# Second attention of a four-layer kernel: output projection as plain fp32 matmuls from single copies, with a new table of places

## The chip, the cores and the metric

The kernel runs on one core of a Trainium2 chip. The metric is the device time of one execution in microseconds (us), the median of three runs: 1369.23 us before the change (1368.45 to 1369.78). The engines are named as in the profile: PE is TensorE's matmul, PEld its weight load, DVE is VectorE, ACT is ScalarE, POOL is GpSimd, SP is SyncE.

## What is computed

Four residual layers over `x` of 4 batches, 512 tokens and 256 features, each on a layer norm of `x`: an attention with biases, a mixing layer, a second attention with low-rank queries and keys and a rotary part, and the mixing layer again. The change is in the second attention, whose end in the reference is:

```python
    attn = jax.nn.softmax(scores, axis=-1)
    out = jnp.einsum('bhnm,bhmd->bhnd', attn, v)
    out = out.transpose(0, 2, 1, 3).reshape(b, n, HEADS * VDIM)
    return out @ Wout            # 16 heads x 128 -> 256
```

## The kernel before

All engines walk through one list of steps, `STEPS`, made by `plan()`; each engine's block has a branch for the steps in which it takes part, and issues its instructions in the list's order. Nothing is reordered on an engine. Semaphores (`Tally`) order the engines against each other: `expect` counts an event in, `next` tells it, `after` waits for it.

The second attention has 64 units, one for each batch and head, and 32 pairs of heads. A unit has four groups `i` of 128 queries; group `i` sees 128(i+1) keys. Its steps are: `b_query` (PE), `b_cos` (DVE), `b_q_sum` (POOL), `b_high` (ACT copies to the reduced format fp32r) and `b_low` (DVE makes the remainder) for the queries; then for each group `b_scores` (PE), `b_max` (DVE), `b_exp` (ACT), `b_inverse` (DVE), `b_scale` (POOL, for group 0 ACT), `b_turnp` (PE transposes the probabilities) and `b_pt` (ACT copies them out of PSUM). A pair has `b_swap` (PE) with `b_swap_sin` (DVE) for the rotary part, `b_values` (PE: probabilities by the 64 latent features of each head, plain fp32, line 1075), and the output projection. Once for each batch come `b_norm` (DVE), `b_turn`, `b_latent`, `b_keys` (DVE adds the rotary part to the keys, ACT copies them, DVE makes the remainder, twice), and `b_ct` (PE transposes the latent, behind the last remainder of the keys; line 1028).

The places: each step of the second attention is put at a number on a common axis, and the list is sorted by it (line 266). A unit is 4 long, a pair 8. `SLOT` (line 81) holds the offset of each kind of step from the start of its group, unit, pair or batch. It has no time in it; it only sets the order on each engine.

The output projection: `Wout` is multiplied into the value weights before the second attention starts, in four `b_weights` steps that stand inside the first mixing layer. For each, ACT copies the product from PSUM to `N_hi` (fp32r) and DVE makes the remainder `N_lo` (line 1626). In the attention, `b_values` leaves 128 x 512 in a PSUM bank; ACT copies it to `U_hi` (fp32r, line 1333, step `b_u_hi`), DVE makes `U_lo` (line 1691, step `b_u_lo`), and `b_out` (line 1078) multiplies in three passes of fp32r matmuls (`three_pass`, lines 828 to 830), in two halves of two tiles each. `b_x` (DVE, line 1704) adds each half to `X`.

```python
                    q.wait_ge(*u_low.after(p))                       # b_out, for each half of a pair
                    for tt in range(2):
                        cols = slice((2 * half + tt) * P, (2 * half + tt + 1) * P)
                        last = three_pass(bank[kb][:, tt * DM:(tt + 1) * DM], U_hi[:, p % 2, cols],
                                          U_lo[:, p % 2, cols], N_hi[:, hp, :], N_lo[:, hp, :], True, True)
```

PSUM: `b_scores` takes banks 0 to 2 in turn, `b_turnp` banks 3 and 4, and every other step of the stage banks 5 to 7 in turn (`acc()`); a bank is free again once the copy or addition that `take` names has been made. For `b_values` that is `U_lo`.

Of the kernel before, what the change touches and what calls it, by code (L numbers as in the profile page):

```python
# [7 lines left out]
F32R = mybir.dt.float32r  # L8
# [116 lines left out]
def plan():  # L125
# [120 lines left out]
    for p in range(PAIRS_B):  # L246
        t = 8 * p
        for part in ("swap", "swap_sin", "values", "u_hi", "u_lo"):
# [29 lines left out]
def hybrid_program(nc, x, wa, ba, bo, ident, mask_tri, wqa, wqb_t, wqb_pe, wqb_sw, wkva, wkvbk_t, wkvbv_t,  # L278
                   wout_b, rope_tab, conv_w, wmix, wv_t, router, wmix_out, rot_tab, out):
    top = ExitStack()  # L280
    with top:
# [48 lines left out]
        Wsw = al("b_Wsw", [P, HEADS // 2, P], F32R)  # L330
        N_hi, N_lo = (al(f"b_{n}", [P, HEADS // 2, DM], F32R) for n in ("Nh", "Nl"))
        Wc_hi, Wc_lo = (al(f"b_{n}", [P, KT, 4, P], F32R) for n in ("Wch", "Wcl"))
# [43 lines left out]
        PT = al("b_PT", [P, 4, TPB, SEQ])  # L376
        U_hi, U_lo = (al(f"b_{n}", [P, 2, SEQ], F32R) for n in ("Uh", "Ul"))
        b_negmax, b_rowsum, b_rinv = (al(f"b_{n}", [P, 8, TPB]) for n in ("negmax", "rowsum", "rinv"))
# [52 lines left out]
        def tally(name):  # L431
# [36 lines left out]
            tally(n) for n in ("m_y_turned", "m_y_high", "m_y_low", "m_out_made", "m_x_added"))  # L468
        absorbed, abs_kept, pool_split, v_absorbed, n_high, n_low = (
            tally(n) for n in ("b_absorbed", "b_abs_kept", "b_w_steps", "b_v_absorbed", "b_n_high", "b_n_low"))  # L470
        bxn_made, bxn_turned, bxt_high, bxt_low, lat_made, qa_high, lat_kept = (
# [6 lines left out]
                               "b_q_low"))  # L478
        b_turned, b_pt, b_valued, u_high, u_low, bo_made, bx_added = (
            tally(n) for n in ("b_p_turned", "b_pt_kept", "b_valued", "b_u_high", "b_u_low", "b_o_made",  # L480
                               "b_x_added"))
# [20 lines left out]
        for at, (step, *k) in enumerate(STEPS):  # L502
# [161 lines left out]
            elif step == "b_weights":  # L664
# [5 lines left out]
                take((step, *k, 0), 0, abs_kept, *k)  # L670
                take((step, *k, 1), 1, n_low, *k)
                for t in (absorbed, abs_kept, v_absorbed, n_high, n_low):
                    t.expect(*k)
# [5 lines left out]
            elif step == "b_turn":  # L679
                take((step, *k), acc(), bxt_low, *k)  # L680
                for t in (bxn_turned, bxt_high, bxt_low):
                    t.expect(*k)
            elif step == "b_latent":
                take((step, *k), acc(), lat_kept, *k)
                lat_made.expect(*k)
                lat_kept.expect(*k)
                if k[1] == 0:
                    qa_high.expect(k[0])
            elif step == "b_keys":
                for t in (keys_added, kc_high, kc_low):  # L690
                    t.expect(*k)
            elif step == "b_ct":
                take((step, *k), acc(), ct_kept, *k)
                ct_turned.expect(*k)
                ct_kept.expect(*k)
            elif step == "b_swap":
                take((step, *k), acc(), swap_kept, *k)
                swap_made.expect(*k)
            elif step == "b_swap_sin":
                swap_kept.expect(*k)  # L700
            elif step == "b_query":
                take((step, *k), acc(), q_cos, *k)
                q_made.expect(*k)
            elif step == "b_cos":
                q_cos.expect(*k)
            elif step == "b_q_sum":
                q_sum.expect(*k)
            elif step == "b_high":
                bq_high.expect(*k)
            elif step == "b_low":  # L710
                bq_low.expect(*k)
            elif step == "b_turnp":
                take((step, *k), ring("t", (3, 4)), b_pt, *k)
                b_turned.expect(*k)
            elif step == "b_pt":
                b_pt.expect(*k)
            elif step == "b_values":
                take((step, *k), acc(), u_low, *k)
                b_valued.expect(*k)
            elif step == "b_u_hi":  # L720
                u_high.expect(*k)
            elif step == "b_u_lo":
                u_low.expect(*k)
# [17 lines left out]
        def _(e):  # L741
# [36 lines left out]
            for step, *k in STEPS:  # L778
# [22 lines left out]
                elif step == "b_begin":  # L801
                    q.wait_ge(*m_x_added.after(0, 3, 1))
                    q.wait_ge(*n_low.after(3))
                    q.wait_ge(*pool_split.after(3, 2))
# [13 lines left out]
        def _(e):  # L818
# [33 lines left out]
            for step, *k in STEPS:  # L852
# [152 lines left out]
                elif step == "b_begin":  # L1005
                    q.wait_ge(*m_x_added.after(0, 3, 1))
                    q.wait_ge(*aggregated.after("m", 0, 3))
                    q.wait_ge(*n_low.after(3))
                    q.wait_ge(*pool_split.after(3, 2))
# [84 lines left out]
        def _(e):  # L1094
# [5 lines left out]
            for at, (step, *k) in enumerate(STEPS):  # L1100
# [170 lines left out]
                elif step == "b_weights":  # L1271
# [5 lines left out]
                    for par in range(2):  # L1277
# [4 lines left out]
                    q.wait_ge(*v_absorbed.after(r))  # L1282
                    copy(N_hi[:, 2 * r:2 * r + 2, :],
                         bank[kb][:, :].rearrange("p (a d) -> p a d", a=2)).then_inc(n_high.next(r), 1)
                elif step == "b_begin":
                    q.wait_ge(*m_x_added.after(0, 3, 1))
                    q.wait_ge(*aggregated.after("m", 0, 3))
                    q.wait_ge(*n_low.after(3))
                    q.wait_ge(*pool_split.after(3, 2))
# [35 lines left out]
                elif step == "b_pt":  # L1325
                    n, i = k
                    kb = bank_of[("b_turnp", n, i)][0]
                    if n >= 4:
# [3 lines left out]
                         bank[kb][:, 0:P * (i + 1)].rearrange("p (j q) -> p j q", q=P)).then_inc(b_pt.next(n, i), 1)  # L1332
                elif step == "b_u_hi":
                    (p,) = k
# [12 lines left out]
        def _(e):  # L1347
# [25 lines left out]
            for at, (step, *k) in enumerate(STEPS):  # L1373
# [241 lines left out]
                elif step == "m_out":  # L1615
# [10 lines left out]
                elif step == "b_weights":  # L1626
                    (r,) = k
                    kb, pair = bank_of[(step, r, 1)][0], slice(2 * r, 2 * r + 2)
                    q.wait_ge(*n_high.after(r))
                    remainder(N_lo[:, pair, :], bank[kb][:, :].rearrange("p (a d) -> p a d", a=2),  # L1630
                              N_hi[:, pair, :]).then_inc(n_low.next(r), 1)
                elif step == "b_begin":
                    q.wait_ge(*m_x_added.after(0, 3, 1))
                    q.wait_ge(*n_low.after(3))
                    q.wait_ge(*pool_split.after(3, 2))
# [51 lines left out]
                elif step == "b_low":  # L1687
                    (n,) = k
                    q.wait_ge(*bq_high.after(n))
                    remainder(BQ_lo[:, n % 3, :], qr[:, n % 3, :], BQ_hi[:, n % 3, :]).then_inc(bq_low.next(n), 1)  # L1690
                elif step == "b_u_lo":
                    (p,) = k
                    kb = bank_of[("b_values", p)][0]
# [20 lines left out]
        def _(e):  # L1714
# [15 lines left out]
            for step, *k in STEPS:  # L1730
# [120 lines left out]
                elif step == "b_begin":  # L1851
                    q.wait_ge(*m_x_added.after(0, 3, 1))
                    q.wait_ge(*n_low.after(3))
                    q.wait_ge(*pool_split.after(3, 2))
# [87 lines left out]
```

## Time and profile before

| | us |
|---|---|
| median of three runs (lowest, highest) | 1369.23 (1368.45, 1369.78) |
| the profiled execution | 1370.44 |
| its span, first to last instruction | 1368.6 |
| of the span: first attention | about 0 to 717 |
| first mixing layer | about 717 to 830 |
| second attention | about 830 to 1259 |
| second mixing layer | about 1259 to 1369 |

Over the span PE is busy 1240.7 us (91%), DVE 980.4 (72%), ACT 875.7 (64%), POOL 683.3 (50%). The mean granted clock of TensorE is 0.956 of full speed; 1.0 is 2.4 GHz and 0.5 is 1.2 GHz. Matmuls are pipelined, so one that shows 0.28 us may be followed by the next 0.12 us later: what an instruction costs TensorE is read from the distance of starts.

### The profile page before, as it was taken

To read this page: it belongs to the slowest core of one execution; us is meant where nothing else is said; L and a number is where in the kernel's file an instruction comes from. 1 tells how busy PE (TensorE), PEld (TensorE's weight loads), DVE (VectorE), ACT (ScalarE), POOL (GpSimd) and SP (SyncE) were. 2 spreads that over 40 slices of the span, in tenths; PEclk is the share of its full clock that TensorE was granted. 3 is DMA by queue.
4 is the path that set the end of the run, shared out by engine and by line. 5 is a ranking of instruction groups with operands and counts; after the bars stand their busy time and mean duration, and the time that the engine had idled before them with its cause. 6 is when DMAs were issued, how large, how long until landed. Compare 5 with 4: busy or idle time off the path is not lost.

```text
span 1368.6 us, 23437 instructions
## 1 busy us (share of the span) xinstructions
PE 1240.7 (91%) x8000; PEld 1091.6 (80%) x8000; DVE 980.4 (72%) x2884; ACT 875.7 (64%) x2451; POOL 683.3 (50%) x704
## 2 busy tenths in 40 slices
PE   5899999999999999999957765999999999996785
PEld 3789999999999999999857754678878878885784
DVE  5676666666666666666755994778887878885696
ACT  3666666666666666666654531868878868776661
POOL 1734435243352534423437671657657657784453
PEclk9999999999999999999989887999999999999897
DMA  4000000000000000100020121000000000000001
GB/s 141 1 31 1 32 1 21 12 1 32 1 32 1 1 31 1 32 1 2 1 70 20 30 67 54 1 1 1 1 1 1 1 1 2 1 1 1 1 16 47
DMA packets 16631, 23.88 MB, mean 17 GB/s; under 512 B 5888, under 2 KB 13440, under 8 KB 15616
## 3 DMA queue, kind: packets, MB, share of 16 engines
q1 hardware_dynamic: 16512, 22.37, 5.1%
q8 instruction: 65, 1.06, 0.3%
q14 instruction: 54, 0.44, 0.1%
HBM read 20.27 MB, written 2.10 MB: 16 GB/s over the span
## 4 chain that ended last, share of the span: by engine, by line
PE 70%; DVE 16%; ACT 7%; POOL 4%; issue 2%; DMA 0%; POOLq 0%; DVEq 0%; ACTq 0%
PE bank L828 17%; PE bank L829 17%; PE bank L830 17%; PE bank L839 9%; PE bank L1075 5%; DVE m_oo L1593 2%; DVE stats L1352 1%; PE bank L834 1%; DVE bank L1430 1%; ACT a_probs L1150 1%; DVE OP_lo L1364 1%; PE bank L1044 1%; PE bank L912 1%; PE bank L890 1%; PE bank L1045 1%
## 5 line engine op out<-in xcount | busy, mean ns | idle before, releaser
L1759 POOL TENSOR_TENSOR a_probs<-a_probs,a_rinv 128x128 f32<-128x128 f32 (+3 forms) x256 | 184.4, 721 | 396.3 <-DVE a_rinv L1437 396.2
L1430 DVE CUSTOM_DVE_ANT_0 bank<-bank,mask 128x128 f32<-128x128 f32 (+3 forms) x512 | 247.9, 489 | 5.6 <-PE bank L830 5.4
L1150 ACT ACTIVATE a_probs<-bank,a_negmax 128x128 f32<-128x128 f32 (+3 forms) x256 | 135.2, 528 | 163.3 <-DVE a_negmax L1430 163.3
L1759 POOL TENSOR_TENSOR b_probs<-b_probs,b_rinv 128x256 f32<-128x256 f32 (+2 forms) x192 | 177.9, 945 | 108.5 <-DVE b_rinv L1437 104.6
L1150 ACT ACTIVATE b_probs<-bank,b_negmax 128x128 f32<-128x128 f32 (+3 forms) x256 | 135.6, 530 | 25.5 <-DVE b_negmax L1430 25.2
L1364 DVE TENSOR_TENSOR a_PTl<-bank,a_PTh 128x384 fp32r<-128x384 f32 (+2 forms) x256 | 116.0, 454 | 9.0 <-ACT a_PTh L1098 0.5
L1098 ACT ACTIVATE a_PTh<-bank 128x384 fp32r<-128x384 f32 (+2 forms) x256 | 105.1, 410 | 26.2 <-PE bank L839 25.7
L1098 ACT ACTIVATE b_PT<-bank 128x128 f32<-128x128 f32 (+3 forms) x256 | 108.1, 442 | 15.6 <-PE bank L839 15.5
L839 PE MATMUL bank<-ident_f,a_probs 128*128 128x128 f32 x640 | 111.9, 273 | 6.8 <-DVE a_PTl L1364 6.8
L828 PE MATMUL bank<-OP_hi,a_W_hi 128*128 128x512 f32 x256 | 107.6, 420 | 2.0 <-DVE OP_lo L1364 1.9
L839 PE MATMUL bank<-ident_f,b_probs 128*128 128x128 f32 x640 | 106.3, 279 | 2.6 <-ACT b_PT L1098 1.4
L1861 POOL TENSOR_TENSOR b_qr<-b_qr,b_qt 64x512 f32<-64x512 f32 x64 | 81.7, 1277 | 45.9 <-DVE b_qt L1677 38.9
L829 PE MATMUL bank<-OP_lo,a_W_hi 128*128 128x512 f32 x256 | 102.3, 400 | 0.0
L1367 DVE SCALAR_TENSOR_TENSOR a_Ql<-bank,a_bias,a_Qh 128x512 fp32r<-128x512 f32 x64 | 48.1, 751 | 75.1 <-ACT a_Qh L1128 75.1
L830 PE MATMUL bank<-OP_hi,a_W_lo 128*128 128x512 f32 x256 | 101.8, 398 | 0.0
L839 PEld LDWEIGHTS bank<-ident_f,a_probs 128*128 128x128 f32 x640 | 81.1, 141 | 19.0 <-DVE a_PTl L1364 8.7
L828 PE MATMUL bank<-OP_hi,b_Qh 128*128 128x128 f32 (+3 forms) x256 | 92.2, 360 | 4.2 <-DVE b_Ql L1364 2.9
L839 PEld LDWEIGHTS bank<-ident_f,b_probs 128*128 128x128 f32 x640 | 74.2, 141 | 19.8 <-ACT b_PT L1098 6.0
L830 PE MATMUL bank<-OP_hi,b_Ql 128*128 128x128 f32 (+3 forms) x256 | 83.6, 326 | 0.0
L829 PE MATMUL bank<-OP_lo,b_Qh 128*128 128x128 f32 (+3 forms) x256 | 83.2, 325 | 0.0
L1367 DVE SCALAR_TENSOR_TENSOR a_Zl<-bank,a_bias,a_Zh 128x512 fp32r<-128x512 f32 x64 | 48.1, 751 | 46.9 <-ACT a_Zh L1176 46.9
L828 PE MATMUL bank<-a_Kh,a_Qh 128*128 128x256 f32 (+2 forms) x192 | 81.2, 423 | 0.0
(192 smaller groups left out, 4158.0 us busy)
## 6 DMA issues: line engine op xcount, KB each, us to landing
raw<-wa SPq DMA_DIRECT2D x7, 1024.0 KB, 4.7
X<-x SPq DMA_DIRECT2D x4, 512.0 KB, 6.6
b_wo<-wout_b SPq DMA_DIRECT2D x4, 512.0 KB, 4.3
out<-X SPq DMA_DIRECT2D x16, 128.0 KB, 1.8
raw<-wa SPq DMA_DIRECT2D x4, 256.0 KB, 5.6
b_qbt<-wqb_t SPq DMA_DIRECT2D x8, 128.0 KB, 2.4
b_wqraw<-wqb_pe SPq DMA_DIRECT2D x8, 128.0 KB, 4.5
raw<-wmix SPq DMA_DIRECT2D x2, 384.0 KB, 4.3
```

What stands on the lines that cost most here:

```text
L828: e.matmul(out_ap, w_hi, x_hi, start=start, stop=False)
L829: e.matmul(out_ap, w_hi, x_lo, start=False, stop=False)
L830: return e.matmul(out_ap, w_lo, x_hi, start=False, stop=stop)
L839: last = e.transpose(bank[k][:, P * j:P * j + P], probs[:, n % 2, i, P * j:P * j + P], ident_f[:, :])
L1075: last = e.matmul(bank[kb][64 * par:64 * par + 64, qs], CT[:, b % 2, j, :], PT[:, (2 * p + par) % 4, j, qs], start=(j == 0), stop=(j == TP ...
L1098: return e.activation(dst, src, ACT.Copy)
L1150: e.activation(probs[:, n % 2, i, 0:cols], bank[kb][:, 0:cols], ACT.Exp, bias=negmax[:, n % 8, i:i + 1], scale=-1.0, accum_out=rowsum[:, n ...
L1364: return e.tensor_tensor(lo, src, hi.bitcast(F32), ALU.subtract)
L1367: return e.scalar_tensor_tensor(out=lo, in0=src, scalar=b_ap, in1=hi.bitcast(F32), op0=ALU.add, op1=ALU.subtract)
L1430: e.tensor_tensor_reduce(s_ap, s_ap, mask[:, SEQ - cols:SEQ], (-SCALE_A, -1.0)[w], 3.0e38, ALU.add, ALU.min, (a_negmax, b_negmax)[w][:, n ...
L1759: e.tensor_tensor(pr, pr, (a_rinv, b_rinv)[w][:, n % 8, i:i + 1].to_broadcast([P, cols]), ALU.mult).then_inc(normed[w].next(n, i), 1)
L1861: e.tensor_tensor(qr[rows, n % 3, :], qr[rows, n % 3, :], qt[rows, p % 2, :], ALU.add).then_inc(q_sum.next(n), 1)
```

## The change

The output projection of the second attention becomes one plain fp32 matmul for each tile instead of three fp32r ones. `U_hi` and `U_lo` become one fp32 copy `U`, made by ACT in the step `b_u_keep`; `N_hi` and `N_lo` become one fp32 copy `N`. The steps of DVE that made `U_lo` and `N_lo` are gone, and the semaphores `u_high`, `u_low`, `n_high`, `n_low` become `u_kept` and `n_kept`; a bank of `b_values` is free when `U` has been copied. The table `SLOT` is replaced as a whole. Buffers, banks and loads stay otherwise.

```diff
 SLOT = {
-    "norm": -40.0, "turn": -38.9, "latent": -34.6, "keys": -23.8, "ct": -22.8, "swap": -5.7, "swap_sin": -4.9,
-    "query": -6.4, "cos": -5.3, "q_sum": -5.45, "high": -3.0, "low": -2.6, "scores": (0.0, 0.0, 0.0, 0.0),
-    "max": (0.6, 0.0, 0.1, 0.1), "exp": (1.2, 0.5, 0.0, 0.3), "inverse": (2.0, 1.3, 2.3, 2.2),
-    "scale": (3.0, 1.0, 2.4, 1.6), "turnp": (7.1, 6.4, 7.1, 5.5), "pt": (6.5, 5.8, 7.6, 6.3), "values": 16.3,
-    "u_hi": 16.7, "u_lo": 16.9, "out": (23.0, 26.5), "x": (23.5, 27.5),
+    "norm": -39.7, "turn": -37.8, "latent": -34.1, "keys": -23.8, "ct": -21.2, "swap": -9.2, "swap_sin": -8.1,
+    "query": -5.7, "cos": -5.2, "q_sum": -5.95, "high": -3.9, "low": -2.2, "scores": (0.0, 0.0, 0.0, 0.0),
+    "max": (0.1, -0.5, 0.0, 0.0), "exp": (1.0, 0.5, 0.9, 0.5), "inverse": (2.7, 1.6, 2.4, 2.5),
+    "scale": (3.1, 0.4, 2.4, 1.6), "turnp": (7.5, 6.5, 7.7, 5.9), "pt": (7.3, 6.3, 8.3, 6.8), "values": 16.3,
+    "u_keep": 16.6, "out": (22.8, 28.4), "x": (23.0, 28.5),
 }
...
             elif step == "b_values":
-                take((step, *k), acc(), u_low, *k)
+                take((step, *k), acc(), u_kept, *k)
...
@@ tensor: b_out
-                    q.wait_ge(*u_low.after(p))
+                    q.wait_ge(*u_kept.after(p))
                     for tt in range(2):
                         cols = slice((2 * half + tt) * P, (2 * half + tt + 1) * P)
-                        last = three_pass(bank[kb][:, tt * DM:(tt + 1) * DM], U_hi[:, p % 2, cols],
-                                          U_lo[:, p % 2, cols], N_hi[:, hp, :], N_lo[:, hp, :], True, True)
+                        last = e.matmul(bank[kb][:, tt * DM:(tt + 1) * DM], U[:, p % 2, cols], N[:, hp, :],
+                                        start=True, stop=True)
@@ scalar: b_weights and b_u_keep
-                    copy(N_hi[:, 2 * r:2 * r + 2, :],
-                         bank[kb][:, :].rearrange("p (a d) -> p a d", a=2)).then_inc(n_high.next(r), 1)
+                    copy(N[:, 2 * r:2 * r + 2, :],
+                         bank[kb][:, :].rearrange("p (a d) -> p a d", a=2)).then_inc(n_kept.next(r), 1)
...
-                    copy(U_hi[:, p % 2, :], bank[kb][:, :]).then_inc(u_high.next(p), 1)
+                    copy(U[:, p % 2, :], bank[kb][:, :]).then_inc(u_kept.next(p), 1)
@@ vector: b_weights and b_u_lo
-                    q.wait_ge(*n_high.after(r))
-                    remainder(N_lo[:, pair, :], bank[kb][:, :].rearrange("p (a d) -> p a d", a=2),
-                              N_hi[:, pair, :]).then_inc(n_low.next(r), 1)
...
-                    q.wait_ge(*u_high.after(p))
-                    remainder(U_lo[:, p % 2, :], bank[kb][:, :], U_hi[:, p % 2, :]).then_inc(u_low.next(p), 1)
```

## Rows read from the trace of the kernel before

**Rows 1.** Windows: busy us of each engine (instructions), clock, DMA share, GB/s.
```profile
core 0: us, PE busy (x) PEld busy (x) DVE busy (x) ACT busy (x) POOL busy (x), PEclk, DMA share, GB/s
1000.00:1130.00 130.00, 126.59 (x840) 103.28 (x838) 105.78 (x353) 98.20 (x302) 82.38 (x82) 0.99 0.00 1
```

**Rows 2.** Waits of PE, 850 to 1262 us: total us, times, longest.
```profile
PE bank L1028 <- DVE OP_lo L1364: 4.8, 3, 1.6
...
PE bank L828 <- DVE b_Ul L1364: 0.7, 1, 0.7
```

**Rows 3.** Time line of PE, starts of `b_values`: start us, us, instruction, count.
```profile
972.83 0.65 PE L1075 MATMUL bank<-b_PT,b_CT 128*64 128x512 f32 x2
...
984.59 0.65 PE L1075 MATMUL bank<-b_PT,b_CT 128*64 128x512 f32 x2
...
1013.79 2.37 PE L1075 MATMUL bank<-b_PT,b_CT 128*64 128x512 f32 x16
...
1027.29 2.38 PE L1075 MATMUL bank<-b_PT,b_CT 128*64 128x512 f32 x16
...
1038.59 1.08 PE L1075 MATMUL bank<-b_PT,b_CT 128*64 128x512 f32 x4
```

**Rows 4.** Time line of PE, a query to a half of `b_out`.
```profile
1030.70 0.48 PE L1044 MATMUL bank<-OP_hi,b_Wq 128*128 128x512 f32 x1
...
1031.78 0.40 PE L1036 MATMUL bank<-OP_hi,b_Wsw 128*128 128x512 f32 x1
...
1032.24 0.28 PE L828 MATMUL bank<-b_Nh,b_Uh 128*128 128x256 f32 x1
...
1032.96 0.40 PE L828 MATMUL bank<-OP_hi,b_Qh 128*128 128x512 f32 x1
```

**Rows 5.** Groups of PE by form: count, busy us, mean ns, idle before.
```profile
L1075 PE MATMUL bank<-b_PT,b_CT 128*64 128x512 f32 x128 | 34.5, 618 | 1.5 <-ACT b_PT L1098 1.5
...
L890 PE MATMUL bank<-a_K,a_Q 128*128 128x128 f32 x128 | 24.8, 276 | 0.5 <-ACT a_K L1126 0.5
```

**Rows 6.** Time line, PE's weight loads of the last `b_values`.
```profile
1251.06 0.14 PEld L1075 LDWEIGHTS bank<-b_PT,b_CT 128*64 128x64 f32 x2 [0.29 <-issue]
1251.48 0.14 PEld L1075 LDWEIGHTS bank<-b_PT,b_CT 128*64 128x64 f32 x2 [0.28 <-issue]
1251.81 0.14 PEld L1075 LDWEIGHTS bank<-b_PT,b_CT 128*64 128x64 f32 x2 [0.18 <-issue]
```

**Rows 7.** Time line of DVE, the remainder `b_Ul` of a steady pair.
```profile
1030.43 0.69 DVE L1364 TENSOR_TENSOR b_Ul<-bank,b_Uh 128x512 fp32r<-128x512 f32 x1 [2.01 <-ACT b_Uh L1098]
```

**Rows 8.** Time line, end of the second attention.
```profile
1252.88 0.39 PE L828 MATMUL bank<-b_Nh,b_Uh 128*128 128x256 f32 x1
...
1253.71 0.69 DVE L1364 TENSOR_TENSOR b_Ul<-bank,b_Uh 128x512 fp32r<-128x512 f32 x1 [3.81 <-ACT b_Uh L1098]
...
1254.55 0.36 PE L828 MATMUL bank<-b_Nh,b_Uh 128*128 128x256 f32 x1 [0.69 <-DVE b_Ul L1364]
...
1255.60 0.69 DVE L1704 TENSOR_TENSOR X<-X,bank 128x512 f32<-128x512 f32 x1 [0.61 <-PE bank L830]
```

**Rows 9.** The chain that ended last, in the first mixing layer: start us, us, what.
```profile
802.03 0.59 DVE b_Nl L1364
...
820.61 0.57 DVE b_Nl L1364
```

**Rows 10.** Time line, first of the three `b_ct` in the running stage.
```profile
916.98 0.69 DVE L1364 TENSOR_TENSOR OP_lo<-b_kk,OP_hi 128x512 fp32r<-128x512 f32 x1 [0.70 <-ACT OP_hi L1098]
...
917.82 0.43 PE L1028 MATMUL bank<-ident_f,b_kk 64*128 64x64 f32 x4 [1.58 <-DVE OP_lo L1364]
```

**Rows 11.** Windows around the granted clock, columns as in the first group.
```profile
918.79:922.20 3.41, 3.41 (x13) 3.14 (x12) 2.66 (x10) 2.22 (x8) 2.41 (x3) 0.50 0.00 0
...
922.20:1120.17 197.97, 194.33 (x1313) 159.42 (x1312) 163.22 (x550) 153.12 (x471) 127.91 (x127) 1.00 0.00 1
```

**Rows 12.** Time line of ACT, the exponential of a group 1.
```profile
1031.63 0.48 ACT L1150 ACTIVATE b_probs<-bank,b_negmax 128x256 f32<-128x256 f32 x1
```

More of the change, by code:

```diff
@@ L247, in plan @@
         t = 8 * p
-        for part in ("swap", "swap_sin", "values", "u_hi", "u_lo"):
+        for part in ("swap", "swap_sin", "values", "u_keep"):
             at(t + SLOT[part], "b_" + part, p)
@@ L330, in hybrid_program @@
         Wsw = al("b_Wsw", [P, HEADS // 2, P], F32R)
-        N_hi, N_lo = (al(f"b_{n}", [P, HEADS // 2, DM], F32R) for n in ("Nh", "Nl"))
+        N = al("b_N", [P, HEADS // 2, DM])
         Wc_hi, Wc_lo = (al(f"b_{n}", [P, KT, 4, P], F32R) for n in ("Wch", "Wcl"))
@@ L376, in hybrid_program @@
         PT = al("b_PT", [P, 4, TPB, SEQ])
-        U_hi, U_lo = (al(f"b_{n}", [P, 2, SEQ], F32R) for n in ("Uh", "Ul"))
+        U = al("b_U", [P, 2, SEQ])
         b_negmax, b_rowsum, b_rinv = (al(f"b_{n}", [P, 8, TPB]) for n in ("negmax", "rowsum", "rinv"))
@@ L468, in hybrid_program @@
             tally(n) for n in ("m_y_turned", "m_y_high", "m_y_low", "m_out_made", "m_x_added"))
-        absorbed, abs_kept, pool_split, v_absorbed, n_high, n_low = (
-            tally(n) for n in ("b_absorbed", "b_abs_kept", "b_w_steps", "b_v_absorbed", "b_n_high", "b_n_low"))
+        absorbed, abs_kept, pool_split, v_absorbed, n_kept = (
+            tally(n) for n in ("b_absorbed", "b_abs_kept", "b_w_steps", "b_v_absorbed", "b_n_kept"))
         bxn_made, bxn_turned, bxt_high, bxt_low, lat_made, qa_high, lat_kept = (
@@ L478, in hybrid_program @@
                                "b_q_low"))
-        b_turned, b_pt, b_valued, u_high, u_low, bo_made, bx_added = (
-            tally(n) for n in ("b_p_turned", "b_pt_kept", "b_valued", "b_u_high", "b_u_low", "b_o_made",
+        b_turned, b_pt, b_valued, u_kept, bo_made, bx_added = (
+            tally(n) for n in ("b_p_turned", "b_pt_kept", "b_valued", "b_u_kept", "b_o_made",
                                "b_x_added"))
@@ L670, in hybrid_program @@
                 take((step, *k, 0), 0, abs_kept, *k)
-                take((step, *k, 1), 1, n_low, *k)
-                for t in (absorbed, abs_kept, v_absorbed, n_high, n_low):
+                take((step, *k, 1), 1, n_kept, *k)
+                for t in (absorbed, abs_kept, v_absorbed, n_kept):
                     t.expect(*k)
@@ L717, in hybrid_program @@
             elif step == "b_values":
-                take((step, *k), acc(), u_low, *k)
+                take((step, *k), acc(), u_kept, *k)
                 b_valued.expect(*k)
[L720 to L723, printed above, removed]
+            elif step == "b_u_keep":
+                u_kept.expect(*k)
             elif step == "b_out":
@@ L802, in _ @@
                     q.wait_ge(*m_x_added.after(0, 3, 1))
-                    q.wait_ge(*n_low.after(3))
+                    q.wait_ge(*n_kept.after(3))
                     q.wait_ge(*pool_split.after(3, 2))
@@ L1007, in _ @@
                     q.wait_ge(*aggregated.after("m", 0, 3))
-                    q.wait_ge(*n_low.after(3))
+                    q.wait_ge(*n_kept.after(3))
                     q.wait_ge(*pool_split.after(3, 2))
@@ L1287, in _ @@
                     q.wait_ge(*aggregated.after("m", 0, 3))
-                    q.wait_ge(*n_low.after(3))
+                    q.wait_ge(*n_kept.after(3))
                     q.wait_ge(*pool_split.after(3, 2))
@@ L1332, in _ @@
                          bank[kb][:, 0:P * (i + 1)].rearrange("p (j q) -> p j q", q=P)).then_inc(b_pt.next(n, i), 1)
-                elif step == "b_u_hi":
+                elif step == "b_u_keep":
                     (p,) = k
@@ L1625, in _ @@
                         tile_stats([4 * l + c for l in range(BATCH)], "m", w, c)
-                elif step == "b_weights":
-                    (r,) = k
-                    kb, pair = bank_of[(step, r, 1)][0], slice(2 * r, 2 * r + 2)
-                    q.wait_ge(*n_high.after(r))
-                    remainder(N_lo[:, pair, :], bank[kb][:, :].rearrange("p (a d) -> p a d", a=2),
-                              N_hi[:, pair, :]).then_inc(n_low.next(r), 1)
                 elif step == "b_begin":
                     q.wait_ge(*m_x_added.after(0, 3, 1))
-                    q.wait_ge(*n_low.after(3))
+                    q.wait_ge(*n_kept.after(3))
                     q.wait_ge(*pool_split.after(3, 2))
@@ L1690, in _ @@
                     remainder(BQ_lo[:, n % 3, :], qr[:, n % 3, :], BQ_hi[:, n % 3, :]).then_inc(bq_low.next(n), 1)
-                elif step == "b_u_lo":
-                    (p,) = k
-                    kb = bank_of[("b_values", p)][0]
-                    q.wait_ge(*u_high.after(p))
-                    remainder(U_lo[:, p % 2, :], bank[kb][:, :], U_hi[:, p % 2, :]).then_inc(u_low.next(p), 1)
                 elif step == "b_x":
@@ L1852, in _ @@
                     q.wait_ge(*m_x_added.after(0, 3, 1))
-                    q.wait_ge(*n_low.after(3))
+                    q.wait_ge(*n_kept.after(3))
                     q.wait_ge(*pool_split.after(3, 2))
```

## The prediction, made before any run of the changed kernel

> **What bounds the kernel now.** I read the windows by stretch first, then TensorE's waits, then the time line of one pair. The second attention is TensorE's: in a stretch of 130 us its matmuls are busy 126.59 us, while VectorE has 105.78, ScalarE 98.20 and GpSimd 82.38 us [rows 1]. Little of the rest is waiting: the largest entry of TensorE's waits there is 4.8 us in 3 pieces, the transposes of `b_ct` behind VectorE, and the wait for `b_Ul`, which the change removes, is 0.7 us, once [rows 2]. The time line gives the same: two starts of `b_values` in undisturbed pairs of heads lie 11.30 us apart (1027.29 and 1038.59), and TensorE is the engine that fills them [rows 3]. So in this stage a TensorE instruction costs its full time, and a VectorE or ScalarE instruction costs nothing as long as it arrives on time.
>
> **The projection itself.** One half of `b_out` is now six matmuls of 256 columns, 0.72 us from its first start to that of the next step (1032.24 to 1032.96), 0.12 us each [rows 4]. The change issues two `e.matmul` per half on plain fp32 data. One such call runs as two matmul instructions: line 890 is called 64 times and shows 128, and line 1075 shows 128 of 512 columns for 64 calls [rows 5]. So a half becomes four instructions of 256 columns. How long is one? The nearest rows are `b_values`, plain fp32 with half as wide a stationary side, two of them side by side. Their weight loads, which step with the matmuls, lie 0.42 us apart at 512 columns and 0.33 us at 384 [rows 6], so 0.82 to 0.86 ns a column, against 0.12 us for 256 in the three passes [rows 4]. That makes 0.210 to 0.220 us for 256 columns, and 0.84 to 0.88 us for a half. I take 0.86: 0.14 us more than now, times 64 halves: +9.0 us (bounds +7.7 and +10.2). All of it lies on the path, since the pairs are TensorE's.
>
> These rows are of 64 stationary columns; none shows a plain pass over the full 128 with more than 128 columns streaming (line 890 has 128, and its 276 ns are those of a shorter pass) [rows 5]. If the two halves of the array only shared what one pass could have alone, a plain pass of 256 would cost what a reduced one costs, 0.12 us, and a half 0.48 us: a rival below. The Trainium skill speaks against that and against this change: "FP8 and Floating Point Precision", section "TensorE Precision Notes", says that true FP32 makes four passes through the array. By that page a half is 2 x 4 x 256 columns at 2.4 GHz, 0.85 us, and the term would be +8.5 us (an estimate); the starts of `b_values` agree with it.
>
> **What it takes off the other engines.** VectorE loses 32 remainders `b_Ul` and four `b_Nl`. A `b_Ul` takes 0.69 us and the engine waited 2.01 us for ScalarE in front of it [rows 7]: cover is plenty, and the 22 us (32 x 0.69) are worth nothing in the steady pairs. At the end of the stage they are: after the last `b_values` ScalarE copies, VectorE makes `b_Ul` from 1253.71, and TensorE idles 0.69 us until 1254.55 [rows 8]. With one copy the last `b_out` can follow the one before it, which started at 1252.88 and then lasts 0.86, at about 1253.78; it starts 0.77 earlier, its first half is 0.14 longer, and the additions that end the stage (from 1255.60) move by about -0.6 us (0 to -0.9). In the first mixing stage two of the four `b_Nl` stand on the chain of waits, 0.59 and 0.57 us [rows 9]. Behind the second stands a remainder of `m_turn` that also waits for ScalarE, so not all comes back: -0.5 us (0 to -1.2). ScalarE's copies stay as many.
>
> **The new places.** They decide more than the copies. I wrote out each engine's order under both tables.
> - `b_ct`. Once in each of three batches TensorE stops 1.58 us before the transposes of `b_ct`, until VectorE has ended the second key remainder (916.98, 0.69 us; the case at 917.82) [rows 10]. The pair with `b_ct` lasts 13.50 us (1013.79 to 1027.29) [rows 3]; less 11.30 and some 0.36 for the transposes it loses 1.84 us. The new table moves `b_ct` behind a scores step and a query, 1.08 us of work (1030.70 to 1031.78) that now covers part [rows 4]. But it also moves the keys on VectorE behind the next unit's first maximum, some 0.3 us later, and on ScalarE it puts the exponential of group 1 before two `b_pt` copies; that exponential waits for a maximum behind the keys, and the transposes of the next unit wait for those copies. I count -0.4 us a batch, -1.2 us together (from +1.5 to all of it, -5.5).
> - `b_norm`. In the pair where it runs, 972.83 to 984.59 is 11.76 us, 0.46 over the steady pair [rows 3]. The new place is just after a group-0 maximum, where VectorE used to wait 2.01 us [rows 7]. I count -0.4 us, three times: -1.2 us (0 to -1.4).
> - The granted clock. It falls to 1.2 GHz, 0.50, twice in the stage once the pairs run, for 3.41 us each, from 918.79 and from 1120.17 on, and is full between [rows 11]. Both times TensorE had just come out of the 1.58 us wait for `b_ct`; after the wait of the middle batch, in the stretch between, it did not fall. At half rate 3.41 us lose 1.7 us. With shorter waits I count on one of the two going: -1.7 us (from +1.7, a third one, to -3.4).
> - `b_swap` goes to another place in the pair, `b_out` of the second half goes one unit later, and ScalarE makes the next queries' `b_high` before `b_u_keep` instead of behind it. TensorE's work is the same in sum. For the steady pair I take zero, and +5.6 us as the upper end (rival two).
>
> **Sum.** +9.0 - 0.6 - 0.5 - 1.2 - 1.2 - 1.7 = +3.8 us. On the profiled execution, 1370.44 us (its span of 1368.6 and 1.84 around it), that is 1374.2; that execution is 1.2 us above the median of the three runs, 1369.23, and against the median, which is what is asked, it is **1373.0 us**.
>
> **Rivals.**
> 1. The new places pay for the projection (not slower). Place: the batch boundaries. If `b_ct` no longer waits (-5.5), `b_norm` neither (-1.4), and both drops of the clock go (-3.4), then +9.0 - 0.6 - 0.5 - 10.3 = -2.4: 1366.8 us. For it: all of this lies within some 4 us of each other around one wait, and VectorE loses work. Against: the keys' chain, two additions, two copies and two remainders one behind the other, is untouched and starts no earlier. It decides from 6.3 us won at the boundaries on, since then less than 2.7 us are left.
> 2. The steady pair gets a wait. The transposes of groups 0 and 1 now come about 1.2 us earlier in the pair, since a half of `b_out` and `b_swap` left the place ahead of them. The banks they need come free by two `b_pt` copies, and these now stand on ScalarE behind the exponential of group 1, which alone takes 0.48 us [rows 12]. By my count the second copy ends within 0.1 to 0.2 us of the time at which TensorE needs it. At 0.2 us in 28 pairs it is +5.6: 1378.6 us. Against: a pair that is 0.28 us longer leaves every other engine more room.
> 3. A plain pass over the full array costs no more than a reduced one, the case above: 0.24 us less a half, -15.4 us in 64, together with the rest about -20.6: 1348.6 us, provided that TensorE still bounds. Against it are the starts of `b_values`, which are never 256 columns in 0.12 us.
> 4. The clock. If plain passes themselves made it fall more often, each drop would cost 1.7 us; three more are 1378.1. Against: `b_values` and the transposes around it fill about 3 us with plain work in all 32 pairs, and the clock fell only after the two waits.
>
> **How the numbers follow.** Forecast, slower by about 3.8 us: 0.55. Rival one 0.20, rival two 0.15, rival three 0.03, rival four 0.07. 0.2% is about what a measurement of this kernel can tell from no change, 2.7 us. The forecast's own spread (the projection's bounds, the boundaries, the clock) runs from about +1 to +8, so a third of its 0.55 falls within 0.2%; rivals two and four are slower; rival one lies half within 0.2% and half faster. Slower 0.37 + 0.22 = 0.59, same 0.18 + 0.10 = 0.28, faster 0.10 + 0.03 = 0.13. The range reaches into rival one below and takes in rivals two and four above, and leaves out rival three and the ends where all bounds fall together: 1367.5 to 1379.5.
>
> **What would show it.** Four instructions at line `e.matmul` of `b_out` per half, 256 columns, some 0.215 us apart; a steady pair of 11.55 to 11.6 us; the pair with `b_ct` at 13.3 to 13.6 and the wait before line 1028's transposes at about 1 us; at most one drop of the clock between 860 and 1250 us; VectorE's `b_Ul` and `b_Nl` gone, and the stage's last `b_out` right behind the one before. I would be wrong in the projection if starts lie 0.12 us apart, and wrong on the places if the steady pair exceeds 11.7 us or the waits at `b_ct` are gone.

## The result, and the profile after

The changed kernel takes 1375.2 us (median of five runs, 1374.6 to 1376.9), the kernel before beside it 1369.25 us (1368.5 to 1370.2): +5.95 us, a ratio of 1.0044, 95% interval 1.0030 to 1.0059. The profiled execution is its slowest, 1376.91 us with a span of 1375.12; the span before is 1368.65. So the traces differ by +6.47 us, half a microsecond more than the medians.

The windows of the changed kernel, 1000 to 1130 us, answer to [rows 1], with the same columns. The second line is nearly the whole run of pairs, to be held against [rows 11].

```profile
1000.00:1130.00 130.00, 128.31 (x796) 101.57 (x795) 99.23 (x340) 99.28 (x300) 81.85 (x81) 1.00 0.00 1
...
872.00:1257.00 385.00, 380.16 (x2378) 299.60 (x2378) 286.27 (x1005) 300.28 (x905) 256.48 (x265) 1.00 0.00 1
```

TensorE is busy 128.31 us of the 130 instead of 126.59, and VectorE has lost 6.6 us (99.23 instead of 105.78). The clock is 1.00 throughout: both drops of [rows 11] are gone.

TensorE's waits, 870 to 1263 us (total, times, longest), answer to [rows 2]. The window of [rows 2] begins 20 us earlier and so takes in the start of the stage, which comes further down:

```profile
PE bank L1026 <- DVE OP_lo L1362: 2.0, 3, 0.7
PE bank L1073 <- ACT b_PT L1096: 1.3, 1, 1.3
PE bank L837 <- ACT b_PT L1096: 0.7, 2, 0.4
```

The wait at `b_ct` (now line 1026) is 0.66 us, three times, where it was 1.58 [rows 10]. Next the time line of TensorE: `b_values` starts [rows 3], the first `b_ct` [rows 10], and the steps around the two halves of `b_out` [rows 4].

```profile
919.52 0.43 PE L1026 MATMUL bank<-ident_f,b_kk 64*128 64x64 f32 x4 [0.66 <-DVE OP_lo L1362]
...
1041.05 2.38 PE L1073 MATMUL bank<-b_PT,b_CT 128*64 128x512 f32 x16
...
1046.23 0.64 PE L837 MATMUL bank<-ident_f,b_probs 128*128 128x128 f32 x3
1046.62 0.31 PE L826 MATMUL bank<-OP_hi,b_Qh 128*128 128x128 f32 x1
...
1050.01 1.02 PE L1083 MATMUL bank<-b_N,b_U 128*128 128x256 f32 x4
...
1052.74 2.37 PE L1073 MATMUL bank<-b_PT,b_CT 128*64 128x512 f32 x16
```

A half of `b_out` is four instructions, as foretold: the group by form shows 256 of them for 64 halves, beside [rows 5].

```profile
L1083 PE MATMUL bank<-b_N,b_U 128*128 128x256 f32 x256 | 66.9, 385 | 0.0
```

Their starts lie 0.216 us apart (median of the distances between neighbours): 0.86 us a half. The steady pair is 11.69 us (1041.05 to 1052.74), not 11.30. And one thing was not in the sum: the three transposes at 1046.23 last 0.39 us until the next step (1046.62). In the kernel before they last 0.24 at the same step:

```profile
1033.66 0.49 PE L839 MATMUL bank<-ident_f,b_probs 128*128 128x128 f32 x3
1033.90 0.31 PE L828 MATMUL bank<-OP_hi,b_Qh 128*128 128x128 f32 x1
```

The changed kernel's weight loads and ScalarE's time line show who is late:

```profile
1046.42 0.20 PEld L837 LDWEIGHTS bank<-ident_f,b_probs 128*128 128x128 f32 x2 [0.24 <-ACT b_PT L1096]
```
```profile
1044.94 0.47 ACT L1148 ACTIVATE b_probs<-bank,b_negmax 128x256 f32<-128x256 f32 x1 [0.44 <-DVE b_negmax L1428]
1045.31 0.19 ACT L1148 ACTIVATION_READ_ACCUMULATOR b_probs<-bank,b_negmax 128x1 f32 x1
1045.40 0.97 ACT L1096 ACTIVATE b_PT<-bank 128x512 f32<-128x512 f32 x2
```

The second and third transposes wait for a bank that a `b_pt` copy frees, and the two copies stand behind the exponential of group 1 [rows 12]. This is rival two's mechanism.

At the end of the stage [rows 8] TensorE runs through its last three halves without a stop, and no remainder is between:

```profile
1257.28 0.82 PE L1073 MATMUL bank<-b_PT,b_CT 128*64 128x256 f32 x8
...
1258.03 2.91 PE L1083 MATMUL bank<-b_N,b_U 128*128 128x256 f32 x12
1258.23 0.60 ACT L1096 ACTIVATE b_U<-bank 128x512 f32<-128x512 f32 x1 [2.56 <-PE bank L1073]
```

Where the 6.47 us of the two traces lie, read from the starts on TensorE:

| stretch | before | after | difference |
|---|---|---|---|
| start to the first scores of the stage | 852.51 | 851.98 | -0.53 |
| first scores to first `b_values` | 19.88 | 21.16 | +1.28 |
| first to last `b_values`, 31 pairs | 378.18 | 382.59 | +4.41 |
| last `b_values` to the second mixing layer | 12.19 | 11.62 | -0.57 |
| second mixing layer, code unchanged | 105.88 | 107.77 | +1.88 |

In the second of these stretches the granted clock is lower after the change, on average 0.76 instead of 0.88 (the column behind POOL; the first line is the kernel before):

```profile
852.51:872.39 19.88, 17.80 (x87) 13.50 (x87) 15.34 (x56) 15.32 (x48) 14.28 (x15) 0.88 0.00 0
851.98:873.14 21.16, 18.12 (x86) 14.60 (x86) 15.96 (x56) 15.34 (x47) 13.86 (x15) 0.76 0.00 1
```

And in the unchanged second mixing layer one product on VectorE takes 1.40 us instead of 0.42, while GpSimd is at work on `m_C_lo` (first the kernel before, then the changed one):

```profile
1318.70 0.42 DVE L1545 TENSOR_TENSOR m_same<-m_same,m_tri 128x256 f32<-128x256 f32 x1
...
1319.34 1.29 POOL L1806 TENSOR_TENSOR m_C_lo<-m_conv,m_C_hi 128x512 fp32r<-128x512 f32 x1 [1.09 <-ACT m_C_hi L1098]
```
```profile
1323.93 1.41 POOL L1793 TENSOR_TENSOR m_C_lo<-m_conv,m_C_hi 128x512 fp32r<-128x512 f32 x1 [0.16 <-ACT m_C_hi L1096]
1324.23 1.40 DVE L1543 TENSOR_TENSOR m_same<-m_same,m_tri 128x256 f32<-128x256 f32 x1
```

And the kinds of pair (distance of `b_values`), with kernels of the next section beside them. The last two lines are the start of the stage and the second mixing layer:

| us | before | after | e1 | e3 | e5 | e8 | e10 |
|---|---|---|---|---|---|---|---|
| projection / table of places | three / old | plain / new | plain / old | plain / new | three / old | three / new | three / old |
| steady pair | 11.30 | 11.69 | 11.59 | 11.56 | 11.31 | 11.56 | 11.31 |
| pair with the keys and `b_ct` | 13.51, with a clock drop 15.04 | 13.44 | 13.55 | 13.41 | 11.31 and 11.88 | 13.33 | 11.31 and 11.88 |
| pair that begins at 972.83 in [rows 3] | 11.76 | 11.69 | 11.90 | 11.56 | 11.76 | 11.56 | 11.30 |
| first scores to first values | 19.88 | 21.16 | 19.91 | 21.17 | 19.89 | 20.10 | 19.87 |
| second mixing layer | 105.88 | 107.77 | 107.39 | 107.72 | 107.38 | 107.43 | 105.54 |

### The profile page after: what moved, and what is told of

Same layout as the page of the kernel before. It is cut to its first block, busy times and chain, and to the rows that moved or that the text cites. A ratio compares the mean times of both kernels' runs of the same rounds, so it can differ in the third digit from the quotient of the medians.

```text
span 1375.1 us, 23145 instructions
## 1 busy us (share of the span) xinstructions
PE 1251.8 (91%) x7872; PEld 1091.0 (79%) x7872; DVE 960.7 (70%) x2848; ACT 881.2 (64%) x2451; POOL 683.7 (50%) x704
## 4 chain that ended last, share of the span: by engine, by line
PE 72%; DVE 14%; ACT 7%; POOL 4%; issue 2%; DMA 0%; POOLq 0%; DVEq 0%; ACTq 0%
PE bank L826 16%; PE bank L827 16%; PE bank L828 16%; PE bank L837 10%; PE bank L1073 5%; PE bank L1083 4%; DVE m_oo L1591 2%; PE bank L832 1%; ACT a_probs L1148 1%; POOL m_ov L1807 1%; DVE stats L1350 1%; DVE OP_lo L1362 1%; PE bank L1043 1%; PE bank L1042 1%; PE bank L910 1%
## 5 line engine op out<-in xcount | busy, mean ns | idle before, releaser
L1096 ACT ACTIVATE a_PTh<-bank 128x384 fp32r<-128x384 f32 (+2 forms) x256 | 105.1, 411 | 26.3 <-PE bank L837 25.8
L1096 ACT ACTIVATE b_PT<-bank 128x128 f32<-128x128 f32 (+3 forms) x256 | 99.7, 438 | 15.3 <-PE bank L837 14.7
L826 PE MATMUL bank<-OP_hi,b_Qh 128*128 128x128 f32 (+3 forms) x256 | 96.3, 376 | 4.6 <-ACT b_probs L1148 2.7
```

Source lines behind the costliest of these rows:

```text
L826: e.matmul(out_ap, w_hi, x_hi, start=start, stop=False)
L1096: return e.activation(dst, src, ACT.Copy)
```

## The experiments

Theory A, the prediction's: the plain pass costs 0.29 us a pair on TensorE's path, and the new places win some of it back at the batch boundaries. Its rivals here: the new table brings a wait into every pair; and the boundary terms have other causes than the ones named. Times are medians; the kernel before took 1369.55, 1369.43 and 1368.92 us beside the three sets of runs.

**e1: the projection alone, in the old table.**

```diff
-    "u_hi": 16.7, "u_lo": 16.9, "out": (23.0, 26.5), "x": (23.5, 27.5),
+    "u_keep": 16.7, "out": (23.0, 26.5), "x": (23.5, 27.5),
```

(the new projection, all other places as before)

> The plain projection with the old places (u_keep where the copy to U_hi stood). Theory A: the projection costs 0.145 us more a half, 0.29 us a pair, and the new places won part of it back at the batch boundaries. Then a steady pair takes 11.30 + 0.29 = 11.59 us, the waits of 1.58 us at b_ct and the drops of the clock behind them are still there, and the kernel takes 1369.25 + 9.5 - 0.6 (end of the stage) - 0.5 (N's remainders) = 1377.6 us (1376.5 to 1379), slower than the changed kernel. Theory B: the new places do nothing, the projection alone is the +6 us: 1375.2 us, with a pair of about 11.5 us.

Measured: 1372.91 us, ratio 1.0018 (1.0009 to 1.0026); its runs lie in two groups, 1370.4 to 1370.8 and 1372.9 to 1373.8, and the median of the 11 is the lowest of the upper one. The steady pair is 11.59, the projection's 0.29 as reckoned (1027.37 to 1038.96), and TensorE's largest wait is still `b_ct`'s. But the clock does not fall between 864 and 1258 us, though that wait is nearly as long as before:

```profile
1027.37 2.38 PE L1073 MATMUL bank<-b_PT,b_CT 128*64 128x512 f32 x16
1038.96 2.37 PE L1073 MATMUL bank<-b_PT,b_CT 128*64 128x512 f32 x16
```
```profile
PE bank L1026 <- DVE OP_lo L1362: 4.1, 3, 1.4
...
```
```profile
864.00:1258.00 394.00, 386.96 (x2431) 310.28 (x2429) 299.59 (x1024) 304.19 (x925) 266.31 (x270) 1.00 0.00 1
```

The projection alone is 2.3 us faster than the whole change, by medians, and both groups of its runs lie below every run of the change. So in sum the new table did not win anything back. It cost.

**e2 and e8: the new table with the three passes.** In e2 `b_Ul` stood ahead of the maximum of group 1; e8 has it behind, and `b_pt` of group 3 one place earlier.

```diff
-    "u_keep": 16.6, "out": (22.8, 28.4), "x": (23.0, 28.5),
+    "u_hi": 16.6, "u_lo": 16.45, "out": (22.8, 28.4), "x": (23.0, 28.5),     # e2
+    "u_hi": 16.6, "u_lo": 16.55, "out": (22.8, 28.4), "x": (23.0, 28.5),     # e8, with "pt": (7.3, 6.3, 8.3, 6.4)
```

> Three passes as before, with the new table of places; the remainder of U stands where VectorE waits, before the second maximum. Theory A: a steady pair takes 11.30 + 0.15 us, the wait of the transposes for ScalarE's copies that the new order brings (29 x 0.15 = +4.3), the pairs at a batch boundary win 1.1 us each (-3.3), and the two drops of the clock go (-3.1): 1369.25 - 2.1 = 1367.2 us (1366 to 1370). Theory B: 1369.3 us, steady pair 11.30.

> The three passes in the new table, with b_Ul on VectorE behind the maximum of group 1 (ahead of it in the earlier run, which delayed that maximum by 0.6 us) and the copies of the second transposes one place earlier, as in the run with the plain pass and a steady pair of 11.56. Theory A (the new table costs nothing in a pair, and the removed remainder is worth nothing): steady pair 11.56 - 0.29 = 11.27, 1372.5 - 9.3 = about 1363 us. Theory B (the new table has room on VectorE only because b_Ul is gone; with it TensorE waits for the copies again): steady pair 11.4 to 11.8, 1368 to 1379 us; the new table then pays only together with the plain pass.

Measured: e2 1379.38 us (1.0072, 1.0060 to 1.0084), a steady pair of 11.77; it does not settle anything, since my own place for `b_Ul` held up the maximum of group 1. e8 1372.36 us (1.0025, 1.0015 to 1.0034), steady pair 11.56, 0.25 more than the same passes in the old table. TensorE's weight loads, ScalarE's time line and VectorE's in e8 show why:

```profile
1044.47 0.20 PEld L839 LDWEIGHTS bank<-ident_f,b_probs 128*128 128x128 f32 x2 [0.31 <-ACT b_PT L1098]
```
```profile
1043.29 0.58 ACT L1150 ACTIVATE b_probs<-bank,b_negmax 128x384 f32<-128x384 f32 x1 [0.79 <-DVE b_negmax L1430]
```
```profile
1041.38 0.69 DVE L1364 TENSOR_TENSOR b_Ul<-bank,b_Uh 128x512 fp32r<-128x512 f32 x1
...
1042.64 0.56 DVE L1430 CUSTOM_DVE_ANT_0 bank<-bank,mask 128x384 f32<-128x384 f32 x1
```

In the new order `b_Ul` is on the way of the maximum of group 2; the exponential waits 0.79 us for that maximum, the copies come later, and the transposes wait. So theory B: the table has room only with `b_Ul` gone. With the plain pass and the same place for the copies (e3) the pair is 11.56 too: in this table the longer pass fills a wait that the three passes have. "The removed remainder is worth nothing" holds for the old table alone, where `b_Ul` had 2.01 us of idle ahead of it [rows 7].

**e3: the change, with one copy earlier.**

```diff
-    ... "pt": (7.3, 6.3, 8.3, 6.8), ...
+    ... "pt": (7.3, 6.3, 8.3, 6.4), ...
```

> The changed kernel with one number of its table moved: b_pt of group 3 at 6.4 instead of 6.8, so that ScalarE copies it before the exponential of group 1 and not behind it. Theory A: the wait of 0.147 us in each steady pair goes, which is 0.147 x 29 = 4.3 us: a pair of 11.55 us and 1371.0 us (1370 to 1372). Theory B, the longer pair is the projection's alone: 1375.2 us, pair 11.69.

Measured: 1372.48 us (1.0024, 1.0015 to 1.0033), 2.7 us less than the change, and the steady pair falls to 11.56:

```profile
1040.05 2.38 PE L1073 MATMUL bank<-b_PT,b_CT 128*64 128x512 f32 x16
1051.61 2.37 PE L1073 MATMUL bank<-b_PT,b_CT 128*64 128x512 f32 x16
```

Theory A's pair to 0.01 us, and 1.5 us short of its time. One offset in the table, which puts the copies ahead of the exponential, takes the wait away.

**e4: the kernel before with only `b_norm` and `b_ct` moved.**

```diff
-    "norm": -40.0, ... "ct": -22.8,
+    "norm": -39.3, ... "ct": -21.4,
```

> The kernel before, with two numbers of its table moved: b_ct at -21.4 (behind b_swap and the second half of b_out) and b_norm at -39.3 (behind the group-0 maximum, where VectorE waits). Theory A: the three waits of 1.58 us at b_ct go, three times 0.46 us at b_norm, and the drops of the clock that follow the waits (2 x 1.53): -9.2 us at most, 1360 us (1360 to 1364). Theory C: the wait only moves, since the keys still hold VectorE and the maxima behind them: 1366 to 1369 us, with TensorE waiting later in the same pair, and the clock decides the rest.

Measured: 1373.7 us (1.0034, 1.0022 to 1.0046; six runs, 1371.6 to 1377.3): slower, where theory A had it faster and theory C level at most. TensorE's waits, 864 to 1258 us:

```profile
PE bank L1028 <- DVE b_qr L1685: 3.7, 3, 1.2
PE bank L828 <- DVE b_Ul L1364: 3.5, 4, 1.0
...
```

The wait went from the keys to what VectorE does behind them: first `b_out` waits for `b_Ul`, then `b_ct` for a bank that the queries' `b_cos` frees. That is theory C's mechanism, at a higher price than it had. The pair with `b_ct` is 14.47 us. And the pair that I had put down to `b_norm` stays at 11.76, though `b_norm` has moved. VectorE and ScalarE there:

```profile
979.20 0.75 DVE L1352 BATCH_NORM_STATS2 stats<-X 128x6 f32<-128x256 f32 x2
979.99 0.25 DVE L1356 BATCH_NORM_AGGREGATE moments<-stats 128x2 f32<-128x6 f32 x2
...
980.20 0.28 DVE L1430 CUSTOM_DVE_ANT_0 bank<-bank,mask 128x128 f32<-128x128 f32 x1
```
```profile
980.57 0.37 ACT L1150 ACTIVATE b_probs<-bank,b_negmax 128x128 f32<-128x128 f32 x1 [0.52 <-DVE b_negmax L1430]
```

Behind a batch's last `b_x` stand the statistics of two tiles, and they hold a maximum and its exponential up by 0.52 us. The trace of the kernel before has it too, on VectorE's time line:

```profile
980.73 0.75 DVE L1352 BATCH_NORM_STATS2 stats<-X 128x6 f32<-128x256 f32 x2
...
985.66 1.69 DVE L1360 TENSOR_SCALAR xn<-X,moments,rstd 128x256 f32<-128x256 f32 x4
```

The statistics lie inside the pair that ends at 984.59 [rows 3]; `b_norm` starts only after it.

**e5, e6, e7: the cause at `b_ct`.** The two `b_keys` steps (addition, ScalarE's copy, remainder, each) run one behind the other and hold VectorE for 4 us (913.47 to 917.59 in the trace before). They are put in two pairs, each where VectorE idles behind a group-0 maximum, and `b_ct` one pair later: e5 with the three passes and the old table, e6 in e3, e7 in e1.

```diff
-            at(t + SLOT["keys"], "b_keys", b, v)
+            at(t + SLOT["keys"] + 8 * v, "b_keys", b, v)
-    "keys": -23.8, "ct": -22.8,
+    "keys": -23.3, "ct": -14.8,       # e5 and e7; e6: -23.8 and -13.2
```

> The kernel before, three passes and all, with one thing moved: the two steps of b_keys, which stood one behind the other on VectorE and held the scores' maximum back until TensorE waited 1.58 us at b_ct, are put in two pairs, each in the 1.9 us in which VectorE waits ahead of b_Ul, and b_ct comes one pair later. Theory A (the wait at b_ct is VectorE's two-step chain, and with the chain spread nothing else is late): the pair with b_ct falls from 13.51 to about 11.9 to 12.0, three times, -4.5 us, and the two drops of the granted clock that followed the wait (1.52 us each in the profile before) go too: 1369.3 - 4.5 - 3.0 = about 1362 us. Theory B (the wait only moves, as when b_ct alone was moved: then the output projection waited 1.0 us for b_Ul and b_ct 1.23 us): 1368 to 1371 us. Theory C (the wait goes, but the clock falls elsewhere): about 1365 us.

> The changed kernel with the copies of the second transposes one place earlier (steady pair 11.56 us, 1372.5 us), and with the two b_keys steps in two pairs and b_ct one pair later. Theory A (0.66 us of wait is left at b_ct, three times, and it goes): the pair with b_ct 12.7 us instead of 13.4, 1372.5 - 2.0 = 1370.5 us, steady pair unchanged at 11.56. Theory B (with nothing of VectorE late, the pair is bound by TensorE alone and the chain moves with b_ct): unchanged, 1372 to 1373 us.

> The plain projection in the old table of places (1372.9 us, steady pair 11.59), with the two b_keys steps in two pairs and b_ct one pair later. Theory A (the 1.37 us wait at b_ct goes, three times): the pair with b_ct 12.1 to 12.3 instead of 13.55, 1372.9 - 4.1 = 1368.8 us, and near 1366.5 us where the second mixing layer has its shorter time. This would be the plain projection's best table, and level with the kernel before; against the three passes with the same split it should be 9.3 - 3.0 = 6 to 9 us slower, the price of the projection by itself (0.29 us in each of 32 pairs). Theory B (the wait only moves): 1371 to 1373 us.

Measured: e5 1363.43 us (0.9961, 0.9948 to 0.9973), e6 1368.11 us (0.9994, 0.9985 to 1.0002), e7 1368.99 us (0.9997, 0.9988 to 1.0006). Theory A in all three, by the pairs: no entry for `b_ct` is left in TensorE's waits of e5, and the pairs are 11.31 and 11.88 (with `b_ct`'s own work) instead of 13.51 or 15.04 and 11.30.

```profile
PE bank L1075 <- ACT b_PT L1098: 1.5, 1, 1.5
PE bank L839 <- ACT b_PT L1098: 1.4, 6, 0.3
PE bank L828 <- DVE b_Ul L1364: 0.7, 1, 0.7
...
```
```profile
1010.00 2.37 PE L1075 MATMUL bank<-b_PT,b_CT 128*64 128x512 f32 x16
...
1021.31 2.37 PE L1075 MATMUL bank<-b_PT,b_CT 128*64 128x512 f32 x16
...
1033.19 2.37 PE L1075 MATMUL bank<-b_PT,b_CT 128*64 128x512 f32 x16
```

e6 gained twice what was expected: the pairs give 379.33 - 375.47 = 3.9 us, 1.3 a batch, so the keys' chain had cost that pair twice what the one wait of 0.66 showed. e7 less e5 is the price of the plain projection by itself: 5.56 us. From first to last `b_values` it is 377.31 - 370.32 = 6.99 us, as much as 25 pairs of 0.28. In the pair of the statistics the longer pass costs 0.14 (11.90 against 11.76), and in the first pair and four of the last six nothing: there TensorE waits for others.

**e9: the start of the stage.** e6, with the first two pairs' query, swap and what follows them at the old places.

```diff
-            at(t + SLOT[part], "b_" + part, n)
+            at(t + (EARLY if n < 4 else SLOT)[part], "b_" + part, n)     # EARLY: the seven old offsets
```

> The kernel with the new table, the copies one place earlier and the b_keys steps in two pairs (1368.1 us; from the first scores to the first values 21.24 us), but the first two pairs' query, swap, cos, q_sum, high and low at the old table's places. In the old table that stretch took 19.86 to 19.91 us whatever the projection. Theory A (the changed kernel's longer start is made by its places: TensorE waits 2.3 us for the first exponential's bank in one piece, where the old order does a query and a swap in between): 19.9 us, first values 1.3 us earlier, 1366.8 us. Theory B (it is the clock's phase and not the places): 21.2 us and 1368.1 us.

Measured: 1365.46 us (0.9976, 0.9966 to 0.9985), 2.65 less than e6, or 2.1 less when each is held against the kernel before beside it. First scores to first values took 20.48 us, between the theories' 19.9 and 21.2. TensorE's longest wait for an exponential's bank there fell from 2.4 us in e6 to 0.5; but transposes then waited 1.2 us for GpSimd's scaling, and the granted clock fell once more, from 861.5 to 864.9. So the first pairs' places make 0.76 us of the longer start, by these two traces. How they do it, and what makes the rest, is not separated, since theory B's clock goes with it in all twelve traces: its mean over this stretch is 0.87 to 0.88 in the six kernels with the old table (19.86 to 19.91 us), 0.83 in e2 and e8 (20.1), 0.80 in e9 (20.48) and 0.76 in the changed kernel, e3 and e6 (21.16 to 21.24). Of the 4.39 us by which the two traces differ, 2.34 lie in the unchanged second mixing layer.

**e10: the statistics.** e5, with the statistics of a batch's last two tiles moved into VectorE's wait ahead of a later `b_Ul`.

```diff
-                    if hp == 7:
+                    if hp == 7 and (half == 0 or b == BATCH - 1):
@@ b_u_lo
+                    if p > 8 and p % 8 == 1:
+                        q.wait_ge(*bx_added.after(p - 2, 1))
+                        tile_stats((p // 2 - 2, p // 2 - 1), "b", p - 2, 1)
```

> The three passes with the b_keys steps in two pairs (1363.4 us), and the statistics of a batch's last two tiles moved from behind its last b_x to VectorE's wait ahead of b_Ul in the pair after (the last batch's stay). Theory A (the 0.46 us that the pair holding b_norm has over a steady one come from these statistics, which stand ahead of a group's maximum, and not from b_norm): that pair 11.31 instead of 11.76, three times, -1.35: about 1362.1 us. Theory B (they come from b_norm): 11.76 stays and 1363.4 us.

Measured: 1360.12 us (0.9933, 0.9921 to 0.9946). The statistics on VectorE, and the pair on TensorE:

```profile
982.96 0.75 DVE L1352 BATCH_NORM_STATS2 stats<-X 128x6 f32<-128x256 f32 x2
```
```profile
969.27 2.37 PE L1075 MATMUL bank<-b_PT,b_CT 128*64 128x512 f32 x16
980.57 2.37 PE L1075 MATMUL bank<-b_PT,b_CT 128*64 128x512 f32 x16
```

Theory A: with the statistics past its end the pair is 11.30. This is the fastest kernel of all, with the three passes: 15 us below the change and 5.3 us below e9, the best with the plain pass. It came out 2 us better than expected, of which 1.84 in the trace are the second mixing layer (107.38 to 105.54).

## Why the prediction was right in its time, and where its steps failed

Predicted +3.8 us and slower; measured +5.95 us, inside the range. The steps, by their own terms:

- **The projection, +9.0.** The pace was right: 0.216 us for 256 columns and 0.86 a half, where 0.84 to 0.88 was read from rows of `b_values`; rival three falls. The Trainium skill, "FP8 and Floating Point Precision", section "TensorE Precision Notes", has true FP32 make four passes; the prediction's estimate from it, 0.85 us a half, agrees with the 0.86 here. What failed is "all of it lies on the path": between e5 and e7 it is 7.0 us, since in some pairs TensorE was waiting anyway.
- **The end, -0.6.** The last `b_values` to the next layer shrank by 0.57 us; the step of [rows 8] that waited 0.69 us is gone. (In the working, 1252.88 and 0.86 make 1253.74, not 1253.78; the term hardly moves.)
- **`N_lo`, -0.5.** The first scores come 0.53 us earlier, but kernels with the same three passes differ by up to 2.1 us at the first latent (831.85 in e8, 833.99 before). Over all traces the first scores come at 849.83 to 852.25 us with the plain pass (mean 851.22) and at 851.59 to 852.51 with the three (851.97): the sign fits, but the ranges overlap, and the term can't be confirmed.
- **`b_ct`, -1.2.** The wait fell from 1.58 to 0.66, and the pair's excess over a steady one from 2.21 to 1.75: -0.46, three times -1.4. Right in size. But e4 shows that moving `b_ct` alone only moves the wait; the keys' double chain was the thing to move.
- **`b_norm`, -1.2.** The 0.46 us are gone (-1.4), so the size is right and the cause wrong: they were the statistics (e4, e10). In the trace before, `b_norm` starts 1.07 us after that pair's end; I had placed it in the pair without reading VectorE's time line there.
- **The clock, -1.7.** Both drops went, not one: 15.04 less 13.51, 1.5 us each, -3.1. But in e1, with the old table, they go too while waits of 1.37 us are left, and in the kernel before the middle one of three equal waits had none. So neither the new places nor the wait as such is shown to make the drop; what does is open.
- **The steady pair, 0.** The step that failed. The pair grew by 0.39 us (11.30 to 11.69), not by the projection's 0.28: by rival two's mechanism, the transposes' 0.15 us (their 0.39 less 0.24), and e3 takes 2.7 us off by one offset. I had counted the second copy within 0.1 to 0.2 us of its need, and judged that a longer pair would give it room. It didn't, since ScalarE's exponential itself waits for VectorE (0.44).
- **Rival one.** The prediction let it decide from 6.3 us won at the boundaries on. That is 9.0 - 2.7 and leaves out the prediction's own -0.6 and -0.5; with them 7.9 us are to be won back, and 5.2 are enough. The three terms there won 1.4 + 1.4 + 3.1 = 5.9, of which the clock's 3.1 came in e1 without the new places. So the boundaries did what the rival needed, and it failed on what it did not have: the steady pair's wait and the start. Between first and last `b_values` the parts close: 7.0 for the projection, less 5.9, and 3.3 for the wait (382.59 less e3's 379.32) make 4.4, and the table of stretches has 4.41. Rival four falls: in the stretch of the pairs the clock fell less often.
- **Not in the sum:** the start of the stage, +1.28 us, and +1.88 in the second mixing layer. That layer takes about 105.5 or about 107.5 us in these traces, with code that no run changed; both projections show both (with three passes e5 and e10, with the plain one e7 and e9), so it is no effect of the projection that the runs show. It goes with the product on VectorE shown above: in the eight traces with the longer layer (107.3 to 108.0 us) its third instance in the layer takes 1.39 to 1.40 us, in the four with the shorter (105.1 to 105.9; before, e4, e9, e10) 0.42 to 0.43. Over both mixing layers of all twelve traces that product is long in the 20 cases where it starts while GpSimd makes an `m_C_lo`, and short in the other 76. That is about 1 us of the 1.88; the rest is not assigned. So single traces can differ by more than the medians.

That the total came out near is partly luck: the missed wait and the start (2.7 and 1.3 us) were set off by a projection term 2.0 us too large and by the second clock drop, 1.4 us more than forecast. The +3.8 corrected by these is +4.4; the other 1.5 of the +5.95 no run assigns, though the second mixing layer's +1.88 in the traces is of that size.

## What to carry to other kernels

Read a table of places and the work it orders as one thing: the new table's pair, with the copies of e3, is 11.56 us with either projection, the old one's 11.30 or 11.59, so a place was worth as much as the arithmetic. When a wait ends with one engine's chain, move the chain into that engine's idle time (e5: -6 us), not the waiting step behind it (e4: +4). And name the cause of a pair's excess from the rows of the engine that is late, with their times inside the pair.

## What the runs showed that was not expected

A plain fp32 instruction over the full 128 stationary columns keeps the pace of one over 64: 0.216 us for 256 columns, against 0.12 for one fp32r instruction. A half takes four of the former or six of the latter, so the plain projection costs about 0.14 us a half more (0.86 against 0.72). The granted clock did not fall between 864 and 1258 us in e1, with three waits of 1.37 us, while it fell twice in the kernel before, with three of 1.58, and once in e4 for 6.8 us, with waits of 1.0 and 1.2 in each of three batches: one such drop is worth as much as five or ten pairs of the projection's difference, and it could not be told from the waits alone.
